# Attention on one core: low halves dealt by key tile, and row maxima from pairs of 64-row matmuls

### What is the reference?

```python
xn = layernorm(x)
q, k, v = heads(xn @ w_qkv.T)                  # 16 heads, 64 wide
q = q * cos + rotate_half(q) * sin + fenc      # k likewise
attn = softmax(q @ k.T * 64 ** -0.5)
s = (attn @ v).merge_heads() @ w_out.T + b_out
y = x + s * silu(ffn(xn))                      # ffn: 8 of 64 experts, 2 shared ones
```

### Which lines change?

Steps are no longer given to VectorE or GpSimd whole. In a "shared" step (all of the first 16 steps of a head, every second one after that) VectorE makes the low half of key tile 0 from PSUM and GpSimd that of tile 1; in the others GpSimd makes both. VectorE thus gets 24 tiles of each 64 (before 28), GpSimd 40 (before 36). ScalarE takes the f16 exponential over 1024 columns as before and the f32 one in two instructions of 512 columns, the one for VectorE in place in the scores' bank. The scores have two banks for each of two steps; the fifth, spare bank is gone. The max tile now contracts over 64 rows, high half of q by high half of k (before 128 rows, with q's low half): two matmuls, on rows 0 to 63 and on rows 64 to 127, write banks 0 and 1 of `ps_a`, and VectorE takes one maximum over both. The other aux items share the one bank 2. `qm2` and `km2` are laid out anew and zero-filled to 128 rows, and one more transfer a head goes to the transfers that the maxima wait for.

```diff
-def by_dve(L):
+def shared(L):
     step = L % (NQ * STEPS)
-    return step % 2 == 1 if step < 16 else step % STEPS in (1, 4, 6)
+    return step < 16 or step % 2 == 0
...
-        ps_a = ctx.enter_context(nc.psum_tensor("ps_a", [P, 2, 512], F32))
+        ps_a = ctx.enter_context(nc.psum_tensor("ps_a", [P, 3, 512], F32))
...
-        ps_s = ctx.enter_context(nc.psum_tensor("ps_s", [P, 5, 512], F32))
+        ps_s = ctx.enter_context(nc.psum_tensor("ps_s", [P, 2, 2, 512], F32))
...
         def aux_bank(k):
-            if len(head_items()) - NV <= k < len(PRE):
-                return ps_o[:].rearrange("p t c -> p (t c)") if (k + 1) % 3 == 2 else ps_a[:, (k + 1) % 3, :]
-            return ps_a[:, k % 2, :]
+            return ps_a[:, 2 if k >= 8 else k % 2, :]
...
+            def max_tiles(U, m, g):                                     # TensorE
...
+                    pe.wait_ge(pair_free, MAX_PAIRS * U + m + MAX_PAIRS * UNITS * g)
+                q = slice(qc * QC + m // 2 * P, qc * QC + m // 2 * P + P)
+                first = 2 * (m % 2) * 512
+                mm(ps_a[:, 0, :], qm1[a][0:DH, q], km1[a][0:DH, first:first + 512], start=True, stop=True)
+                mm(ps_a[:, 1, :], qm2[a][DH:P, q], km1[a][DH:P, first + 512:first + 1024], start=True, stop=True)\
+                    .then_inc(pair_ready, 1)
...
-                    last = mm(dst, qm1[a][:, q0:q0 + P], km1[a][:, kc * 512:(kc + 1) * 512], start=True, stop=True)
...
             def scores(L, i, g):                                        # TensorE
...
-                if L >= 2 and i != kept(L):
-                    pe.wait_ge(probs_ready, L - 1 + PAIR_STEPS * g)
-                if L >= 2 and i == kept(L) and by_dve(L - 2):
-                    pe.wait_ge(pl_dve, 2 * dve_steps(L - 2) + 1 + 2 * PAIR_DVE * g)
+                if L >= 2 and i == 1:
+                    pe.wait_ge(exp_pool, pool_tiles(L - 1) + PAIR_POOL * g)
+                if L >= 2 and i == 0 and shared(L - 2):
+                    pe.wait_ge(pl_dve, dve_tiles(L - 1) + PAIR_DVE * g)
...
-                last = mm(dst, km2[a][0:DH + 2, kt], qm2[a][0:DH + 2, q], start=False, stop=True)
+                last = mm(dst, km2[a][:, kt], qm2[a][:, q], start=False, stop=True)
...
+                        scores(L + LEAD, 1, g)                          # TensorE, unit()
+                        scores(L + LEAD, 0, g)
+                    M, m = max_pair(U, s)
+                    if not (last and M >= UNITS):
+                        max_tiles(M, m, g)
+                    for i in range(2 * QT):
+                        times_v(L, i, g)
...
+                nc.scalar.activation(ph[:, L % 4, :].rearrange("p (i q) -> p i q", i=2), ps_s[:, L % 2, :, :], ACT.Exp, scale=SCALE)\
+                    .then_inc(exp_high, 1)
...
+                for n in range(pool_tiles(L), pool_tiles(L + 1)):
...
+                    nc.scalar.activation(pf[:, n % PF, :], ps_s[:, L % 2, i, :], ACT.Exp, scale=SCALE).then_inc(exp_pool, 1)
+                if shared(L):
+                    act.wait_ge(exp_high, L + 1 + PAIR_STEPS * g)
+                    nc.scalar.activation(ps_s[:, L % 2, 0, :], ps_s[:, L % 2, 0, :], ACT.Exp, scale=SCALE).then_inc(exp_dve, 1)
...
+            def take_max(U, m, g):                                      # VectorE
+                dve.wait_ge(pair_ready, MAX_PAIRS * U + m + 1 + MAX_PAIRS * UNITS * g)
+                V.tensor_reduce(max_p[:, U % 2, m // 2, m % 2:m % 2 + 1], ps_a[:, 0:2, :].rearrange("p b q -> p (b q)"), AX.X, ALU.max)\
+                    .then_inc(pair_free, 1)
...
             def low_probs(L, g):
-                if by_dve(L):
-                    dve.wait_ge(probs_ready, L + 1 + PAIR_STEPS * g)
-                    for i in (kept(L), 1 - kept(L)):
...
-                        V.tensor_tensor(pl[:, L % 4, c], full, ph[:, L % 4, c], ALU.subtract).then_inc(pl_dve, 1)
+                if shared(L):
+                    dve.wait_ge(exp_dve, dve_tiles(L + 1) + PAIR_DVE * g)
+                    V.tensor_tensor(pl[:, L % 4, 0:QC], ps_s[:, L % 2, 0, :], ph[:, L % 4, 0:QC], ALU.subtract).then_inc(pl_dve, 1)
...
+                    if not (last and M >= UNITS):                       # VectorE, unit()
+                        take_max(M, m, g)
+                    if not (last and L + LEAD - 1 >= PAIR_STEPS):
+                        low_probs(L + LEAD - 1, g)
+                    for it in items(U, s, last):
                         aux(it, k, g, hn, False, 1 - hd % 2)
```

More of the change, by code:

```diff
@@ L29 @@
 PAIR_STEPS = UNITS * STEPS
-PF = 4
+PF = 8
 MAX_UNIT = 32768.0
@@ L47 @@
 DMA = 16
-MOVES_MAX = 12
-MOVES_REST = 6
+MOVES_MAX = 15
+MOVES_REST = 3
+MAX_PAIRS = QT * KC // 2
 MAX_AT = 2
@@ L57, with dve_tiles, pool_tiles, max_pair @@
 SPLIT_AT = 27
-def by_dve(L):
+def shared(L):
     step = L % (NQ * STEPS)
-    return step % 2 == 1 if step < 16 else step % STEPS in (1, 4, 6)
[L66 to L75, removed]
+    return step < 16 or step % 2 == 0
+def dve_tiles(L):
+    return sum(shared(i) for i in range(L))
+def pool_tiles(L):
+    return 2 * L - dve_tiles(L)
+PAIR_DVE = dve_tiles(PAIR_STEPS)
+PAIR_POOL = pool_tiles(PAIR_STEPS)
 assert PAIR_POOL % PF == 0
+def max_pair(U, s):
+    return (U + 2, s - MAX_AT) if s >= MAX_AT else (U + 1, s - MAX_AT + STEPS)
 def items(U, s, last):
@@ L83, in items @@
     sl = STEPS * qc + s
-    M, m = (U + 2, s - MAX_AT) if s >= MAX_AT else (U + 1, s - MAX_AT + STEPS)
-    if not (last and M >= UNITS):
-        out += [("max", M, i // KC, i % KC) for i in (2 * m, 2 * m + 1)]
     if s == MAX_AT and not (last and U + 1 >= UNITS):
@@ L105, in head_items @@
     return [(k, c) for c in range(4) for k in ("proj", "rot")] + [("v", i) for i in range(len(V_AT))]
[L108 to L113, removed]
+PRE = head_items() + [("turn_max", 0)]
+AHEAD = STEPS - MAX_AT
 AP = sum(len(items(U, s, False)) for U in range(1, UNITS + 1) for s in range(STEPS))
@@ L198, in program @@
         wo_sb = sb("wo_sb", [P, D], F32)
-        pf = sb("pf", [P, PF, 2 * QC], F32)
+        pf = sb("pf", [P, PF, QC], F32)
         ph = sb("ph", [P, 4, 2 * QC], F16)
         pl = sb("pl", [P, 4, 2 * QC], F16)
-        max_p = sb("max_p", [P, 2, QT, KC], F32)
+        max_p = sb("max_p", [P, 2, QT, 2], F32)
         max_n = sb("max_n", [P, 2, QT], F32)
@@ L251, in program @@
         aux_ready, aux_free = sem("aux_ready"), sem("aux_free")
+        pair_ready, pair_free = sem("pair_ready"), sem("pair_free")
         v_high = sem("v_high")
@@ L255, in program @@
         max_ready, max_high, max_rows = sem("max_ready"), sem("max_high"), sem("max_rows")
-        s_ready, probs_ready = sem("s_ready"), sem("probs_ready")
+        s_ready = sem("s_ready")
+        exp_high, exp_dve, exp_pool = sem("exp_high"), sem("exp_dve"), sem("exp_pool")
         pl_dve, pl_pool = sem("pl_dve"), sem("pl_pool")
@@ L265, in aux_bank @@
         def aux_bank(k):
-            if len(head_items()) - NV <= k < len(PRE):
-                return ps_o[:].rearrange("p t c -> p (t c)") if (k + 1) % 3 == 2 else ps_a[:, (k + 1) % 3, :]
-            return ps_a[:, k % 2, :]
+            return ps_a[:, 2 if k >= 8 else k % 2, :]
         def aux_before(k):
-            return k - 2 if len(head_items()) - NV + 2 <= k < len(PRE) else k - 1
+            return k if k > 8 else k - 1
         block = ctx.enter_context(nc.Block())
@@ L305, in move @@
                 for dst, src, p0 in ((qm1[a][0:DH, c], qk_hi, 0), (qm1[a][DH:P, c], qk_lo, 0),
-                                     (km1[a][0:DH, c], qk_hi, DH), (km1[a][DH:P, c], qk_hi, DH)):
+                                     (km1[a][0:DH, c], qk_hi, DH), (km1[a][DH:P, c], qk_hi, DH), (qm2[a][DH:P, c], qk_hi, 0)):
                     sp.dma_start(dst, src[p0:p0 + DH, c]).then_inc(moved_max, DMA)
-                for dst, src, p0 in ((qm2[a][0:DH, c], qk_hi, 0), (km2[a][0:DH, c], qk_lo, DH)):
-                    sp.dma_start(dst, src[p0:p0 + DH, c]).then_inc(moved_rest, DMA)
+                sp.dma_start(km2[a][DH:P, c], qk_lo[DH:P, c]).then_inc(moved_rest, DMA)
             def max_row(U, consumed):
@@ L315, in max_row @@
                 for part in range(2):
-                    sp.dma_start(qm2[a][DH + part:DH + part + 1, qc * QC:(qc + 1) * QC]
+                    sp.dma_start(qm2[a][part:part + 1, qc * QC:(qc + 1) * QC]
                                  .rearrange("o (t q) -> o t q", t=QT),
@@ L341, in _ @@
             for dst, src, p0 in ((qm1[0][0:DH, :], qk_hi, 0), (qm1[0][DH:P, :], qk_lo, 0),
-                                 (km1[0][0:DH, :], qk_hi, DH), (km1[0][DH:P, :], qk_hi, DH)):
+                                 (km1[0][0:DH, :], qk_hi, DH), (km1[0][DH:P, :], qk_hi, DH), (qm2[0][DH:P, :], qk_hi, 0)):
                 sp.dma_start(dst, src[p0:p0 + DH, :]).then_inc(moved_max, DMA)
-            for dst, src, p0 in ((qm2[0][0:DH, :], qk_hi, 0), (km2[0][0:DH, :], qk_lo, DH)):
-                sp.dma_start(dst, src[p0:p0 + DH, :]).then_inc(moved_rest, DMA)
```

(133 more changed lines are left out.)

5 lines of the change are left out of this document (removed).

### What does the profiler show before the change?

How to read it: one execution, slowest core, us unless ns; L and a number is a source line. 1 busy time by engine, 2 the same in 40 slices (tenths; PEclk the granted TensorE clock), 3 DMA queues, 4 the chain that set the end, 5 groups by cost and what they waited for, 6 DMA issues and landing times.

```text
span 1579.1 us, 47038 instructions
## 1 busy us (share of the span) xinstructions
PE 1461.5 (93%) x17712; PEld 921.7 (58%) x17712; DVE 1325.7 (84%) x2387; ACT 1128.2 (71%) x1272; POOL 993.0 (63%) x626
## 2 busy tenths in 40 slices
PE   7799969999999999999999999999999999999987
PEld 5578625556565665556555655565556655565555
DVE  7678978898788888888888888987888878888885
ACT  4534327877688777877787778776887778778875
POOL 2667727675666666675758576756666666758544
PEclk7899959999999999999999999999999999999998
DMA  6000021010020202020202011100202020202000
GB/s 227 4 1 0 1 45 28 22 27 21 5 46 2 46 2 49 2 46 2 49 2 46 2 28 23 26 22 5 46 2 46 2 49 2 46 2 44 28 2 28
DMA packets 33637, 42.55 MB, mean 27 GB/s; under 512 B 6864, under 2 KB 25968, under 8 KB 32624
## 3 DMA queue, kind: packets, MB, share of 16 engines
q1 hardware_dynamic: 33424, 39.50, 10.3%
HBM read 13.14 MB, written 1.05 MB: 9 GB/s over the span
## 4 chain that ended last, share of the span: by engine, by line
PE 52%; DVE 24%; issue 18%; POOL 2%; ACT 1%; DMA 1%; DVEq 1%; SPq 0%; POOLq 0%; ACTq 0%
PE ps_a L391 13%; DVE max_p L858 11%; DVE pl L968 9%; PE ps_s L555 7%; PE ps_s L556 7%; PE ps_o L577 5%; PE ps_o L579 4%; PE ps_o L580 4%; PE ps_a L414 2%; POOL hid_lo L1045 1%; PE ps_a L373 1%; PE ps_a L374 1%; PE ps_a L375 1%; PE ps_y L373 1%; PE ps_y L374 1%
## 5 line engine op out<-in xcount | busy, mean ns | idle before, releaser
L1089 POOL TENSOR_TENSOR pl<-pf,ph 128x1024 f16<-128x1024 f32 x288 | 614.3, 2136 | 466.0 <-ACT ph L728 465.5
L858 DVE TENSOR_REDUCE max_p<-ps_a 128x1 f32<-128x512 f32 x1015 | 672.5, 685 | 137.9 <-PE ps_a L391 136.5
L579 PE MATMUL ps_o<-v,ph 128*128 128x64 f16 x4096 | 462.9, 195 | 0.0
L577 PE MATMUL ps_o<-v,ph 128*128 128x65 f16 x4096 | 461.9, 193 | 1.0 <-POOL pl L1089 0.8
L580 PE MATMUL ps_o<-v,pl 128*128 128x65 f16 x4096 | 459.8, 192 | 0.0
L391 PE MATMUL ps_a<-km,qm 128*128 128x512 f16 x1015 | 393.4, 388 | 52.5 <-DVE max_p L858 33.9
L577 PEld LDWEIGHTS ps_o<-v,ph 128*128 128x128 f16 x4096 | 384.2, 96 | 70.1 <-issue 16.0
L579 PEld LDWEIGHTS ps_o<-v,ph 128*128 128x128 f16 x4096 | 382.3, 97 | 66.8 <-issue 2.7
L555 PE MATMUL ps_s<-qm,km 128*128 128x512 f16 x1024 | 390.0, 381 | 19.2 <-issue 16.4
L725 ACT ACTIVATE pf<-ps_s 128x1024 f32<-128x1024 f32 x288 | 295.0, 1024 | 147.0 <-PE ps_s L556 140.3
L556 PE MATMUL ps_s<-qm,km 66*128 66x512 f16 x1024 | 392.6, 383 | 0.0
(11 more groups left out here) (164 smaller groups left out, 1641.7 us busy)
## 6 DMA issues: line engine op xcount, KB each, us to landing
qm<-qk_hi SPq DMA_DIRECT2D x30, 128.0 KB, 2.4
km<-qk_hi SPq DMA_DIRECT2D x30, 128.0 KB, 2.4
qm<-qk_hi SPq DMA_DIRECT2D x60, 64.0 KB, 2.0
km<-qk_hi SPq DMA_DIRECT2D x60, 64.0 KB, 2.1
w_sb<-w SPq DMA_DIRECT2D x2, 1280.0 KB, 7.1
w_in<-w_head SPq DMA_DIRECT2D x16, 160.0 KB, 2.6
qm<-max_r SPq DMA_DIRECT2D x128, 1.0 KB
qm<-qk_lo SPq DMA_DIRECT2D x15, 128.0 KB, 2.4
```

Source lines behind the costliest of these rows:

```text
L577: mm(dst[:, 0:OW], ph[:, L % 4, c], v_sb[a][:, kt, 0:OW], start=(kt == 0 and qt == 0), stop=False, skip_group_check=True)
L579: mm(dst[:, 0:DH], ph[:, L % 4, c], v_sb[a][:, kt, OW:OW + DH], start=False, stop=False, skip_group_check=True)
L858: V.tensor_reduce(max_p[:, U % 2, qt, kc:kc + 1], src, AX.X, ALU.max).then_inc(aux_free, 1)
L1089: G.tensor_tensor(pl[:, L % 4, :], pf[:, pool_steps(L) % PF, :], ph[:, L % 4, :], ALU.subtract).then_inc(pl_pool, 1)
```

### How long did it take before?

| what | value |
|---|---|
| time, median of 3 (lowest, highest) | 1582.36 us (1576.62, 1588.26) |
| profiled execution, its own time | 1580.88 us |
| span of its profile | 1579.1 us |
| granted TensorE clock, mean | 0.969 |
| busy: TensorE, VectorE | 1461.5 us (93%), 1325.7 us (84%) |
| busy: ScalarE, GpSimd | 1128.2 us (71%), 993.0 us (63%) |

### What did the forecast say?

A loop between VectorE and TensorE, neither full, was taken as the bound: 512 steps of 2.62 us (1341) plus 238 hardly touched. Steps win about 23 us, the prologue loses about 5; 1570 us, set somewhat above that sum, range 1530 to 1620.

### What happened to the run time?

The kernel now needs 5.5% more time.

The changed kernel takes 1669.19 us (median of 4 runs, 1663.19 to 1670.76), the kernel before 1579.69 us (median of 4, 1576.62 to 1588.26): a ratio of 1.055, with a 95% interval of 1.050 to 1.060. It is slower by about 89 us, where 1570 us were forecast.

The account below looks back on a forecast made before the run.

Parts of the forecast that it names:

- one ring of 2.80 us: Shared steps: hand-overs 0.10, scores and pair 0.83, maximum 1.19, low half 0.68 in series, 2.80 us a step.
- 1.19: VectorE: one maximum of 1024 columns was put at about 1.19 us, replacing two of 0.69 us.
- 1.68 us: Alternating half, step without a low half: 0.05 + 0.39 + 0.05 + 1.19 = 1.68 us; two steps take 4.5.
- ScalarE's 4.6: Alternating half: ScalarE's 4.6 us for two steps decides, about 2.35 us a step with its copies.
- Its sum: Whole kernel: 512 steps win about 23 us, the prologue loses about 5; 1570 us was set somewhat above.
- The mean of both halves: All 512 steps: shared and alternating halves average 2.58 us a step, winning about 23 us.
- The 2.62: Step of the kernel before, from 611 maxima in 800 us at two a step; 512 steps are 1341 us.
- The strongest way to the other side: TensorE: pair enters late or its halves run serially, 0.17 to 0.22 us a ring, near 1615 us; slower 0.32.
- the 0.39 that was feared: TensorE: the pair cannot enter until the scores ahead have left, 0.39 us in place of 0.22.
- ScalarE's added instruction: ScalarE: second exponential of 1.03 us becomes two of about 0.63, making 2.29 us a step.
- The prologue loses about 5 us: Prologue: its maxima no longer take turns over banks, losing about 5 us.

### Why was the prediction wrong?

The main cause of the outcome is a ring through two engines, each working in program order. The low half of one step lets TensorE make the next scores of key tile 0; the pair of max matmuls is issued behind those scores; VectorE's maximum waits for the pair; and the next low half is issued behind that maximum. In a row of shared steps (those in which VectorE makes a low half) this takes 0.74 + 0.54 + 0.43 + 1.14 = 2.85 us a step; in each, VectorE stands idle 1.03 us for the pair and TensorE 0.64 us for the low half. With only the pair moved ahead of the scores on TensorE the kernel took 1496.7 us, and with only the low half moved ahead of the maximum on VectorE 1516.0 us, where the change took 1669.2 and the kernel before 1579.7. Cutting the ring at either end thus gave back 153 to 172 us without a single instruction less. All else that the change brought, from the 64-row matmuls to the one bank for the further work, is in those two kernels as well.

**The shared steps stand in one ring of 2.80 us, longer than before.** The mechanism was right, and 2.85 was measured in the regular steps. From the low half's end to the maximum it took 0.09 us more than the sum had, since the pair started 0.31 us after the score matmul ahead of it, not 0.22; the maximum gave back 0.05, as the next low half started 1.14 us behind its start, not 1.19. The Trainium skill, "TensorEngine Tiling (Array Packing)", section Key Properties, says that a change of tiling mode drains TensorE; the trace agrees as far as it shows about 0.1 us on entering the 64-row pair, where two 128-row matmuls stand 0.22 apart.

**In the alternating half (the last 16 steps of a head, every second one shared) a step without a low half needs only 1.68 us, so two steps take 4.5, and ScalarE's 4.6 decides: 2.35 a step.** This is the step that failed. The 1.68 counted one pair and one maximum, as if the next pair could follow at once. In TensorE's order all matmuls with V and four score matmuls stand between two pairs, so the short step took 2.03 us, and 2.38 with an item of V (a piece of the projection of the values, handed out to the step), beside 2.85 for the shared one: 4.88 to 5.23 for two. With everything in it the short steps took 2.26 us on the mean and the shared ones 2.96, or 2.61 a step; 0.26 x 256 = 67 us of what the forecast lacked. Its sum came to 1564 us, the forecast of 1570 was set somewhat above it, and the profiled span was 1668.0. Most of the rest, 0.15 x 256 = 39 us, is the shared half (the first 16 steps of a head), put at 2.80 and measured at 2.95; of this the ring is 0.05, and the remainder lies in two steps a head, about where the loop returns (4.42 and 3.26 us on the mean).

**The mean of both halves is 2.58 against 2.62 before: 23 us won.** The two sides of that comparison were not alike. The 2.62 was a measured mean with all further work, the split of the next head's weights into halves and the loop's return in it; 2.80 and 2.35 were bare rings. By the same measure the shared half took 2.95 after and 2.80 before, the alternating half 2.61 and 2.45. The ring was called longer than before, and still the sum came out shorter, because the shared half was never read from the trace of before.

**The strongest way to the other side: the pair enters late or its halves run one after the other, near 1615 us.** The first came half true (0.31 us, between 0.22 and the 0.39 that was feared), the second not. The halves start together (1169.24 and 1169.25 us with the pair ahead of the scores; 1176.89 both in the change itself). With the pair over 128 rows in the same place the kernel took 1703.1 us, so the 64-row form shortened the ring, by 0.10 us a turn. The late entry's 0.09 us a turn, over 384 shared steps about 35 us by estimate, is not the whole slowdown of 89.

**What the change brought besides the pairs was hidden by them.** With the low halves dealt as in the change, but each maximum again from one 128-row matmul with its own bank and release, the kernel took 1495.6 us, 5.7% below the kernel before. How much of that is the dealing, and how much comes from the further work's own bank and the maxima's fixed places, was not separated. The pairs, placed behind the scores, then cost 1.055/0.943 = 1.12 times that. Even freed of the ring they win nothing more: 1496.7 us with the pair ahead of the scores.

**ScalarE's added instruction.** It costs what was forecast (0.60 and 0.61 us for 512 columns), and ScalarE waited 179.6 us of 800 for scores in the change. **The prologue loses about 5 us.** Its first matmul with V starts 11 us later (244.9 against 233.6), and of these the first unit's maxima are probably a part: its first pairs start 2.4 and 1.9 us apart, waiting for one pair of banks.

### What carries over to other kernels?

Where two engines hand work to each other and each keeps its program order, write the ring down as a list of starts: what each instruction waits for, and what stands ahead of it on its own engine. If the producer of one item stands behind a wait for the consumer's other item, the engines take turns, and moving an instruction that waits for nothing new ahead of the wait can be worth more than making any of them shorter (here 172 us, where the shorter 64-row pair was worth 34 within the ring). Compare a forecast step with the same stage of the kernel before, read by the same measure, and put into a "short" step all that the in-order engine has between its two ends.

### What did the runs show of the hardware?

Two 64-row matmuls on different halves of the rows start within 0.01 us of each other, but among 128-row matmuls they save TensorE next to nothing: about 0.1 us passes extra on entering (0.31 in place of 0.22) and 0.32 to 0.33 until the next matmul starts, so a pair costs about 0.42 us, and two 128-row matmuls of 512 columns 0.43.

The same SBUF-to-SBUF instruction of VectorE (f32 to f16, 320 columns) took 0.38 us with the pair ahead of the scores, 0.61 us in the kernel before, and 1.32 us with that pair over 128 rows, each with a spread below 0.01 us over its 14 records in the window of 300 to 1450 us. What differs is where it falls against GpSimd's subtractions (f32 to f16, SBUF to SBUF). In the kernel before (timeline):

```profile
810.29 2.13 POOL L1089 TENSOR_TENSOR pl<-pf,ph 128x1024 f16<-128x1024 f32 x1 [1.52 <-ACT ph L728]
...
811.99 0.61 DVE L847 TENSOR_SCALAR w_hi<-w_in,wmax 128x320 f16<-128x320 f32 x1
```

GpSimd ends at 812.42, VectorE at 812.60. Over the traces of all seven kernels each of the 63 longer records of this instruction ends 0.18 to 0.19 us behind a subtraction that was at work when it started, or began within 0.02 us. The instruction behind it (two tensors in, 320 columns) took 0.55 us with no subtraction at work at its start, and otherwise, in 70 records, ended 0.35 us behind the subtraction. That this is what holds VectorE up is read from these times; no run tested it.
